# Scores from two half-precision pieces on 32-row tiles, stacks filled within SBUF, one bias for the softmax, and channel mixing placed in the attention

## The diff under test

Each of q and k is split into two fp16 pieces, scaled by constants, and all four products of pieces are added by one product over 32 rows of a head (4 x 8), so that the four heads of a group stand in the 128 rows. The pieces are copied to the stacks by SBUF-to-SBUF transfers, the first group's in chunks, the other groups' after the flag is known. The shift of each query, its rows and its transfers are gone: one constant from the largest norms is the exponential's bias. The channel mixing leaves the stretch ahead of attention; its products, 256 columns at a time, stand in 40 units of the first query block, its relu on VectorE, its gate's exponential between the others on ScalarE. The slow branch is written anew, with its own data paths, and is skipped with these inputs. Cut to its core:

```diff
-    NB = 6
-    HR = 2 + NB * HD
+    NB = 4
+    HR = NB * HD
@@ sync
-            store_k(0)
-            store_q(0, q_mid[0])
...
-                load_stack(1, slice(CH * j, CH * (j + 1)), stack_in)
...
-                sp.dma_start(shifts[:, :, c], shiftp[:, :, c]).then_inc(shift_mid[part], 16)
-                sp.wait_ge(shift_mid[part], 16)
+            def stack(s, g, c, done):
+                for b in range(NB):
+                    k = b // 2 if s == 0 else b % 2
+                    sp.dma_start(stacks[s][b::NB, g, c], piece[HG * HD * g:HG * HD * (g + 1), s, k, c]).then_inc(done, 16)
+            for j in range(NC):
+                sp.wait_ge(S["piece_ready"], 2 * j + 1)
+                stack(1, 0, slice(CH * j, CH * (j + 1)), k_first_in[j])
+                if j == 0:
+                    sp.wait_ge(S["piece_ready"], 2)
+                    stack(0, 0, slice(0, CH), q_first_in)
...
+            def attention():
+                for g in range(1, G):
+                    stack(1, g, slice(0, T), k_in[g])
+                    stack(0, g, slice(0, T), q_in[g])
+                    if g == 1:
+                        stack(0, 0, slice(CH, T), q_rest_in)
@@ scalar
-                    act.activation(piece[s][j][:, 0, :], bank[2 + s], ACT.Copy).then_inc(S["high_ready"], 1)
+                    act.activation(piece[:, s, 0, c], bank[2 + s], ACT.Copy, scale=SPLIT[s]).then_inc(S["high_ready"], 1)
-                    relu(j - 1)
...
-            for j in range(NC - 1):
-                exp_r(j)
-                mixing_v(j)
-                        act.activation(probs[:, u % 4, 2 * half:2 * half + 2, :], psum[:, b:b + 2, :], ACT.Exp, scale=SCALE).then_inc(S["exps_done"], 1)
+                    act.activation(probs[:, u % 4, 2 * half:2 * half + 2, :], psum[:, b:b + 2, :], ACT.Exp,
+                                   bias=bias[:, 0:1], scale=1.0 / (UNIT / math.log(2.0))).then_inc(S["exps_done"], 1)
+            def attention():
+                act.wait_ge(S["bias_ready"], 1)
+                for u in range(G * NKT):
+                    exps(0, u)
+                    if u == 26:
+                        exp_r(0)
...
+                with act.Fori(1, NQ) as r:
+                    for u in range(G * NKT):
+                        exps(r, u)
@@ vector
-                    dve.tensor_tensor(left[:, s, :], bank[2 + s], p[:, 0, :], ALU.subtract).then_inc(S["left_ready"], 1)
-                    dve.tensor_copy(p[:, 1, :], left[:, s, :]).then_inc(S["middle_ready"], 1)
+                    dve.scalar_tensor_tensor(piece[:, s, 1, c], bank[2 + s], SPLIT[s], piece[:, s, 0, c],
+                                             ALU.mult, ALU.subtract).then_inc(S["piece_ready"], 1)
+            dve.wait_ge(S["bias_mm"], 1)
+            dve.tensor_scalar(bias[:, :], bank[7][:, P:P + 1], -0.5 * SCALE, None, ALU.mult).then_inc(S["bias_ready"], 1)
+                relu(0)
+                relu(1)
+                relu(2)
+                divide(0, 0)
+                relu(3)
+                gate(0)
+                divide(0, 1)
...
@@ tensor
-                    for h in range(2):
-                        pair = HG // 2 * g + half
-                        rows = slice(64 * h, 64 * h + HR)
-                        mm = pe.matmul(bank[2 * (n % 3) + h], k_stack[rows, pair, P * kt:P * (kt + 1)],
-                                       q_stack[rows, pair, r * CH:(r + 1) * CH], start=True, stop=True)
+                    for h in range(2 * half, 2 * half + 2):
+                        rows = slice(HR * h, HR * (h + 1))
+                        mm = pe.matmul(bank[2 * ((2 * u + half) % 3) + h % 2], k_stack[rows, g, P * kt:P * (kt + 1)],
+                                       q_stack[rows, g, r * CH:(r + 1) * CH], start=True, stop=True)
+            def mix_part(b, w, j, k, done):
+                half, part = divmod(k, 2)
+                c = slice(CH * j + CH // 2 * half, CH * j + CH // 2 * (half + 1))
+                out = bank[b][:, CH // 2 * half:CH // 2 * (half + 1)]
+                if part == 0:
+                    pe.matmul(out, mix[:, w, 0, :], xnT[:, c.start + 1:c.stop + 1], start=True, stop=False)
+                else:
+                    mm = pe.matmul(out, mix[:, w, 1, :], xnT[:, c], start=False, stop=True)
+                    if half:
+                        mm.then_inc(done, 1)
+            def channel_mix(u):
+                g, k = divmod(u, NKT)
+                b = 7 - g % 2
+                if k == 2:
+                    pe.wait_ge(S["acc_free"], g + 2)
+                if g == 0 and 2 <= k < 14:
+                    key_part(b, (k - 2) // 4, (k - 2) % 4)
...
+                        attend(r, u, last)
+                        if r == 0:
+                            channel_mix(u)
```

More of the change, by code:

```diff
@@ L60, in two_layer_kernel @@
     moe_t = moe.rearrange("(n p) c -> p n c", p=P)
[L62 to L65 removed]
+    NB = 4
+    HR = NB * HD
+    wide_qk = nc.dram_tensor("wide_qk", (2, C, T), fp32, kind="Internal").ap()
+    wide_y = nc.dram_tensor("wide_y", (C, T), fp32, kind="Internal").ap()
     ctx = ExitStack()
@@ L333, in _, with wide_attention @@
[L333 to L340, removed]
+            def wide_attention():
+                for j in range(NC):
+                    sp.wait_ge(k_first_in[j], 16 * NB)
+                sp.wait_ge(q_first_in, 16 * NB)
+                sp.wait_ge(S["wo_last_in"], 16 * HG)
+                sp.sem_inc(S["wide_clear"], 1)
+                for s in range(2):
+                    sp.wait_ge(S["wide_copied"], s + 1)
+                    sp.dma_start(wide_qk[s], region_q[:, s * T:(s + 1) * T]).then_inc(wide_stored, 16)
+                sp.wait_ge(wide_stored, 32)
+                sp.wait_ge(S["wide_ones"], 1)
+                sp.sem_inc(wide_packed, 16 * HG)
+                with sp.Fori(0, G) as g:
+                    sp.wait_ge(S["wide_y"], g * NQ + 1)
+                    for s, aug in ((0, q_aug), (1, k_aug)):
+                        sp.dma_start(aug[0:HD, :, :], wide_qk[s].rearrange("(h d) t -> d h t", d=HD)[:, bass.ds(g * HG, HG), :]).then_inc(wide_in, 16)
+                    sp.wait_ge(S["wide_shifts"], g + 1)
+                    for h in range(HG):
+                        sp.dma_start(q_aug[HD:HD + 1, h, :], wide_shift[h:h + 1, :]).then_inc(wide_shift_in, 16)
+                    with sp.Fori(0, NQ) as r:
+                        sp.wait_ge(S["wide_y"], g * NQ + r + 2)
+                        for h in range(HG):
+                            sp.dma_start(wide_y[bass.ds(g * (HG * HD) + HD * h, HD), bass.ds(r * CH, CH)],
+                                         y_g[32 * h:32 * h + HD, 0, :]).then_inc(wide_packed, 16)
+                sp.wait_ge(wide_packed, 16 * HG * (G * NQ + 1))
+                sp.dma_start(yT, wide_y).then_inc(wide_y_in, 16)
+                sp.wait_ge(S["wide_done"], 1)
+                sp.dma_start(out_t, xs[:, :, :]).then_inc(done_out, 16)
+                sp.wait_ge(done_out, 16)
@@ new lines, in attention @@
+            def attention():
[4 more added lines that the diff above has]
+                        stack(0, 0, slice(CH, T), q_rest_in)
+                for s in range(2):
+                    sp.sem_inc(y_packed[s], 16)
+                with sp.Fori(0, NQ - 1) as r:
+                    for g in range(G):
+                        pack(r, g)
+                pack(NQ - 1, 0)
+                pack(NQ - 1, 1)
+                store(0)
+                store(1)
+                pack(NQ - 1, 2)
+                store(2)
+                for half in range(2):
+                    n = TPC * (NC - 1) + half * TPC // 2
+                    sp.wait_ge(S["x1_ready"], 2 * NC + half)
+                    sp.dma_start(out_t[:, n:n + TPC // 2, :], xs[:, n:n + TPC // 2, :]).then_inc(done_out, 16)
+                sp.wait_ge(done_out, 16 * (NC + 1))
@@ L342, in _ @@
+            sp.wait_ge(S["flag_ready"], 1)
+            wide = sp.value_load(flag[0:1, 0:1], min_val=0, max_val=1)
+            with sp.If(wide):
+                wide_attention()
+            with sp.Else():
+                attention()
         @block.gpsimd
@@ L418, in _, with square @@
                 rsqrt(j)
[L420 to L429, removed]
+            def square(j):
+                pool.wait_ge(S["relu_ready"], j + 1)
+                c = slice(CH * j, CH * (j + 1))
+                pool.tensor_tensor(buf_a[:, c], buf_a[:, c], buf_a[:, c], ALU.mult).then_inc(S["kact_ready"], 1)
+            pool.wait_ge(S["flag_ready"], 1)
+            wide = pool.value_load(flag[0:1, 0:1], min_val=0, max_val=1)
+            with pool.If(wide == 0):
+                for j in range(NC):
+                    square(j)
         @block.scalar
@@ L535, in _ @@
                                bank[4].rearrange("p (t h d) -> p t h d", t=TPC, h=H), ACT.Copy).then_inc(S["v_aug_ready"], 1)
+            copy_turned(0)
+            for j in range(NC):
+                if 0 < j < NC - 1:
+                    copy_turned(j + 1)
```

(315 more changed lines are left out.)

413 lines of the change are left out of this document (136 added, 277 removed).

## The computation

```python
xn = layernorm(x)
x = x + attn(xn, w_qkv, w_out) + ffn(xn, W_r, W_k, W_v, mu_r, mu_k)

def attn(x, w_qkv, w_out):                      # 16 heads of 8 channels, 2048 tokens
    q, k, v = split(x @ w_qkv, 3)               # each to (head, token, 8)
    att = softmax(einsum('bhqd,bhkd->bhqk', q, k) / sqrt(8))
    return merge_heads(einsum('bhqk,bhkd->bhqd', att, v)) @ w_out

def ffn(x, W_r, W_k, W_v, mu_r, mu_k):
    prev = shift_by_one_token(x)
    xr = mu_r * x + (1 - mu_r) * prev
    xk = mu_k * x + (1 - mu_k) * prev
    return sigmoid(xr @ W_r.T) * (square(relu(xk @ W_k.T)) @ W_v.T)
```

## The kernel as it stood

| what | value |
|---|---|
| time, median of 3 | 671.68 us (671.59 to 671.9) |
| profiled execution: time, span | 671.76 us, 670.0 us |
| mean granted TensorE clock | 0.972 of full speed |
| ScalarE busy | 551.1 us (82%) |
| TensorE matmul busy | 551.7 us (82%) |
| VectorE busy | 226.3 us (34%) |
| GpSimd busy | 73.4 us (11%) |

### Its profile

One profiled execution on the slowest core, in us unless ns is written; L12 is line 12 of the kernel. 1 busy time (PEld: TensorE's weight loads), 2 busy tenths in 40 slices (PEclk: granted clock), 3 DMA queues, 4 the chain that ended last, 5 costly groups with the idle time before them and its releaser, 6 DMA issues.

```text
span 670.0 us, 10845 instructions
## 1 busy us (share of the span) xinstructions
PE 551.7 (82%) x3826; PEld 163.2 (24%) x3827; DVE 226.3 (34%) x348; ACT 551.1 (82%) x716; POOL 73.4 (11%) x88
## 2 busy tenths in 40 slices
PE   2974999389488888888888888888888888888885
PEld 2634998244111111111111111111111111122122
DVE  5599970487831130303113030311303031130304
ACT  1263666056399999999999999999999999988983
POOL 6173443244000000000000000000000000000000
PEclk9996999789889999999999999999999999999998
DMA  9323654239770000002000000300000000001000
GB/s 213 114 97 68 160 151 114 63 110 215 159 194 1 5 2 4 5 1 51 1 5 2 4 5 1 51 1 5 2 4 5 0 5 1 5 2 35 2 20 16
DMA packets 34802, 31.78 MB, mean 47 GB/s; under 512 B 6425, under 2 KB 29051, under 8 KB 34762
## 3 DMA queue, kind: packets, MB, share of 16 engines
q1 hardware_dynamic: 33514, 29.07, 18.3%
q0 software_dynamic: 1248, 2.14, 0.9%
HBM read 18.93 MB, written 11.61 MB: 46 GB/s over the span
## 4 chain that ended last, share of the span: by engine, by line
ACT 36%; issue 32%; PE 16%; DMA 6%; DVE 4%; POOL 2%; ACTq 2%; SPq 1%; POOLq 0%; DVEq 0%
ACT probs L557 36%; PE psum L915 3%; PE psum L906 3%; PE psum L1058 2%; POOL routed L404 2%; DMA moe<-buf_b 1%; DMA stacked<-probs 1%; ACTq L553 1%; PE psum L916 1%; PE psum L1074 1%; DMA buf_b<-moe 1%; PE psum L865 1%; DMA shifts<-xn 1%; PE psum L900 1%; DMA wts<-in_w_t 1%
## 5 line engine op out<-in xcount | busy, mean ns | idle before, releaser
L557 ACT ACTIVATE probs<-psum 128x1024 f32<-128x1024 f32 x512 | 470.1, 1183 | 14.7 <-PE psum L1074 14.7
L1058 PE MATMUL psum<-probs,v_aug 128*9 128x512 f32 x2048 | 269.0, 597 | 62.3 <-ACT probs L557 62.3
L1074 PE MATMUL psum<-q_stack,k_stack 50*128 50x512 bf16 x1024 | 157.1, 384 | 9.9 <-DMA q_stack<-shifts 8.6
L799 DVE COPY y_work<-psum 128x512 f32<-128x512 f32 x15 | 10.4, 692 | 342.4 <-PE psum L1058 342.4
L1074 PEld LDWEIGHTS psum<-q_stack,k_stack 50*128 50x128 bf16 x1024 | 29.8, 94 | 230.0 <-ACT probs L557 211.8
L1058 PEld LDWEIGHTS psum<-probs,v_aug 128*9 128x9 f32 x2048 | 30.4, 88 | 188.1 <-ACT probs L557 185.3
L807 DVE RECIPROCAL y_work<-y_work 128x512 f32<-128x512 f32 x15 | 50.3, 3353 | 0.5
L460 ACT ACTIVATE v_aug<-psum,b 128x128 f32<-128x128 f32 x92 | 26.3, 368 | 16.5 <-PE psum L906 13.8
L410 POOL DMA_INDIRECT moe<-buf_b x23 | 25.3, 1099 | 40.6 <-ACT buf_b L469 39.5
L859 PE MATMUL psum<-ident,xn 128*128 128x128 f32 x32 | 7.2, 373 | 23.9 <-DVE xn L586 23.9
L915 PE MATMUL psum<-q_stack,v_aug 128*128 x184 | 24.5, 276 | 1.3 <-ACT buf_b L469 1.2
(11 more groups left out here) (172 smaller groups left out, 365.2 us busy)
## 6 DMA issues: line engine op xcount, KB each, us to landing
q_stack<-in_expert_w SPq DMA_DIRECT2D x23, 256.0 KB, 2.8
k_stack<-stacked SPq DMA_DIRECT2D x8, 384.0 KB
q_stack<-stacked SPq DMA_DIRECT2D x8, 384.0 KB, 6.4
q_stack<-in_expert_w SPq DMA_DIRECT2D x1, 2048.0 KB
stacked<-probs SPq DMA_DIRECT2D x5, 384.0 KB, 3.3
routed<-pad SPq DMA_DIRECT2D x1, 1518.0 KB, 12.3
buf_b<-routed SPq DMA_DIRECT2D x23, 64.0 KB, 2.1
stacked<-probs SPq DMA_DIRECT2D x5, 256.0 KB, 3.4
```

The source lines that it names most:

```text
L557: act.activation(probs[:, u % 4, 2 * half:2 * half + 2, :], psum[:, b:b + 2, :], ACT.Exp, scale=SCALE).then_inc(S["exps_done"], 1)
L1058: mm = pe.matmul(bank[6 + g % 2][32 * h:32 * h + HD + 1, :], v_aug[:, kt, HG * g + h, :], probs[:, u % 4, h, :], start=(kt == 0), stop=(kt ...
L1074: mm = pe.matmul(bank[2 * (n % 3) + h], k_stack[rows, pair, P * kt:P * (kt + 1)], q_stack[rows, pair, r * CH:(r + 1) * CH], start=True, st ...
```

## Timing with the edit

New time over old: 1.0532, so slower.

| kernel | median | ratio to before, 95% interval |
|---|---|---|
| before | 671.63 us | |
| after | 707.73 us | 1.0532 [1.0514, 1.0551] |

The kernel became 36.1 us slower. The lines to read first are the busy times of the engines on the page after, and the group of the attention's exponentials: its input tiles, its count, its busy time, its mean, and the idle time before it.

What follows compares the result with a forecast made beforehand. The prediction took ScalarE to bound the kernel where the change acts. From 671.7 us it took 23 for the earlier start and added 2.4 for gate exponentials and 6 for stalls: 657 us, between 648 and 664.

Steps and rivals of the forecast that it cites:

- The step that failed: Steady attention: 256 units, one repeating every 1.83 us, cost about 468 us, and the change leaves that alone.
- The start: Ahead of attention: the first exponential comes at about 160 instead of 183.36, 23 us gained.
- The estimate of 7 us: From about 152.5 to the first exponential: 5 us for last norms, flag and bias, 2 us for values and branch.
- The mixing: First query block of attention: four gate exponentials add 2.4 us on ScalarE, 256-column products in forty units add 6 us.
- The rival on the other side: Attention's scores: 32-row products not side by side, 0.9 us a unit, 31 us more, near 688 us; slower overall 0.07.

## Review

### Why the prediction was wrong

The main cause of the outcome is the bias operand of the attention's exponentials. Given to the kernel before by itself, a bias column made it 715.59 us instead of 671.87; taken out of the kernel after, the time fell from 707.73 us to 668.82. Each of the 512 exponentials takes about 0.09 us more with it, and they stand back to back on ScalarE, which bounds attention: the stretch from the first to the last grew by 44.0 us in the one case (475.0 to 519.0) and shrank by 39.8 us in the other (528.3 to 488.5).

**The step that failed** is the sentence that the 256 units of attention (a unit is two exponentials of 128x1024, with the matrix products around them) cost about 468 us "and the change leaves that alone". It looked at TensorE's side of the unit, the smaller score products, and passed over the one edit on the engine that bounds: `bias=bias[:, 0:1]`. A unit went from 1.83 to 2.01 us, and the forecast's sum had no term for it. The price could have been read beforehand from two groups on the page before, both ScalarE passes of 128x128 from PSUM (busy us, mean ns, idle before):

```profile
L460 ACT ACTIVATE v_aug<-psum,b 128x128 f32<-128x128 f32 x92 | 26.3, 368 | 16.5 <-PE psum L906 13.8
...
L454 ACT ACTIVATE v_aug<-psum 128x128 f32<-128x128 f32 x23 | 6.4, 278 | 7.7 <-PE psum L900 7.4
```

One, a gelu, has a bias operand (`psum,b`), the other, a copy, has none, and they differ by 90 ns. The two run different functions, so the rows alone did not prove it, but an exponential and a plain copy of 128x512 both took 597 ns in that kernel, so the function was no good explanation. 512 x 90 ns is 46 us, and with that term the forecast would have stood at 703 us. The Trainium skill, "ScalarE: Activation LUTs", section "What ACT_TABLE_LOAD costs", gives about 93 ns for each operand that is a 128x1 column; the runs agree within some 7 ns (86 ns, from 44.0 us over 511 steps).

**The start** was forecast 23 us earlier and came 17.0 us earlier: the first exponential at 165.4, not at 160. The miss against 160 is 5.4 us; the rest of the 6.0 is a misread row, as the first exponential before started at 182.4 and not at 183.36. The mechanism was right, since the third piece, the mixing, the way through DRAM and the shifts all left the path, and ScalarE's passes of the chunks ended at 151.6, near the 152.5 forecast. The estimate of 7 us from there to the first exponential, 5 for the norms, the flag and the bias and 2 for the values and the branch, was too small: from 152.5 it took 12.9 us. The value projections of three chunks with their copies took 7.5 us (153.1 to 160.6), while the norms, the flag and the bias were worked out beside them. Then 2.8 us of empty issue lay at the branch; what fills them is not shown. The first scores took 0.7 us, and the load of the exponential's table, for which the forecast had no term, 1.28 us; in the kernel before it had run at 162.5 us, while the chain of waits went through the store of the pieces to DRAM. The value projections ran at a granted TensorE clock of 0.50 (1.2 GHz) between 155 and 160 us, 2.1 us for eight of their instructions; in the profiled run without the bias column the clock was 1.00 (2.4 GHz) there, they took 1.16 us, and the first exponential started at 162.4. The clock fell to 0.56 between 153 and 154 us. TensorE had waited 2.04 us for VectorE shortly before, but so it had in the run whose clock stayed, so what decides between the two is not seen here.

**The mixing** was forecast at 8.4 us (2.4 for four gate exponentials, 6 for stalls in forty units). Leaving it out of the kernel without the bias column gained 9.9 us. This term was nearly right, in part by luck, as two errors offset each other: a product of 256 columns took 0.63 us of TensorE's time, not 0.5, and the wait that it could fill in a unit of 1.83 us was 0.46 us, not 0.25, because the scores had become shorter (0.40 us for 0.61).

**The rival on the other side** was that 32-row tiles would not run side by side, so that the scores of a unit would need 0.9 us, which would end near 688 us. The direction came, by another way: the score products of a unit fell from 0.61 to 0.42 us. That these tiles do overlap shows at the start of attention, at a granted clock of 0.50, where two products alone took as long as the four of a unit (start, duration):

```profile
166.56 0.61 PE L1150 MATMUL psum<-region_q,region_k 32*128 32x512 f16 x2 [2.12 <-ACT probs L544]
...
169.44 0.61 PE L1150 MATMUL psum<-region_q,region_k 32*128 32x512 f16 x4
```

The slowing has nothing to do with them, since the unit is 1.83 us again with them once the bias is gone.

The terms as measured: 657 forecast, +39.8 for the bias in this kernel, +6.0 for the start, +1.5 for the mixing, and +3.6 for the rest of the stretch. This last is read from the kernel without bias column and mixing, whose exponentials took 478.6 us from the first to the last, against 475.0 before; 3.1 us of it are gaps between query blocks. That gives 707.9, against 707.73 measured; since the terms are parts of the same stretches, the sum had to close and proves nothing more. The bias alone, in the kernel before, was worth 44.0 us; the 4.2 us between the two are put down mostly to the units with mixing, where ScalarE has to wait for TensorE once the exponentials are shorter. Even without the bias column the kernel took 668.82 us, 12 us more than forecast and above its range; the rest of the change is worth 0.4% (668.82 us against 671.87).

### What to carry to other kernels

First look at every edit of the instruction that stands back to back on the bounding engine, its operands too, and only then at the work that has been made smaller elsewhere; 0.09 us on each of 512 such instructions outweighed the 17.0 us that were saved ahead of them. To price an operand, compare groups of the page that differ in it, by their input names and the duration of one; in a back-to-back series take the time from one start to the next, since the mean of the recorded durations misled here (1302 and 1393 ns for the same step of 1.005 us). When work moves off a path, ask what else it had been carrying or hiding: here a table load.

### What the runs showed of the hardware

- A bias column of 128x1 costs ScalarE 0.086 us an instruction in a back-to-back series, whether it holds zeros or a computed number: the pitch of a 128x1024 exponential from PSUM is 0.915 us without it (half of 1.83) and 1.005 us with it (half of 2.01).
- Four fp16 products over 32 rows by 512 columns, issued in two pairs, take 0.40 to 0.42 us together; four bf16 products over 50 rows, on 64-row tiles, took 0.61 us.
- The same operand was worth 44.0 us where ScalarE alone set the pace and 39.8 us in the kernel with the mixing in the first query block, where ScalarE's waits for the scores grew from 8.8 to 13.4 us once it was gone.
